# The mix's work spread over layers 1 to 5 of a six-layer graph kernel, with some start-up pieces issued later

**Trace summary.** The page is one execution under the profiler, slowest core; times in us unless marked ns, Lnnn a source line. Parts: engine busy times, 40 slices in busy tenths (PEclk is TensorE's granted clock), DMA queues, the critical chain, the costliest instruction groups (busy, mean ns, idle before and its releaser), DMA issues.

```text
span 4148.2 us, 69338 instructions
## 1 busy us (share of the span) xinstructions
PE 3749.0 (90%) x26358; PEld 2041.1 (49%) x26358; DVE 2084.4 (50%) x6774; ACT 1414.9 (34%) x2665; POOL 2764.0 (67%) x2845
## 2 busy tenths in 40 slices
PE   2899999999899999998889988889888999999999
PEld 1455545444455454454444544445444465656656
DVE  9787766444373222543315323244211476767766
ACT  6555555100051000410003200032000367777777
POOL 5555555566665666666666666666666679999997
PEclk9999999999999999999999999999999999999999
DMA  6334341455425555355342555534344300000000
GB/s 209 129 110 139 111 169 69 160 172 170 140 94 177 198 192 170 111 178 188 125 145 102 178 176 170 172 107 148 128 142 149 134 11 12 20 21 11 20 10 14
DMA packets 203707, 506.19 MB, mean 122 GB/s; under 512 B 33860, under 2 KB 137872, under 8 KB 196848
## 3 DMA queue, kind: packets, MB, share of 16 engines
q1 hardware_dynamic: 120016, 273.74, 18.2%
q0 software_dynamic: 83360, 227.95, 18.2%
HBM read 412.08 MB, written 89.48 MB: 121 GB/s over the span
## 4 chain that ended last, share of the span: by engine, by line
PE 68%; issue 11%; DVE 10%; ACT 5%; another core or an unknown queue 2%; DMA 2%; POOL 2%; SPq 0%; POOLq 0%; ACTq 0%; DVEq 0%
PE bank L1153 41%; PE bank L2388 5%; PE bank L2371 5%; PE bank L1189 4%; PE bank L2356 4%; PE bank L1263 3%; PE bank L956 2%; DMA sg<-pieces_d,ssrc 2%; DVE ohk L755 1%; ACT h L2427 1%; DVE ohl L754 1%; ACT f L2428 1%; DVE zh L2134 1%; PE bank L2034 1%
## 5 line engine op out<-in xcount | busy, mean ns | idle before, releaser
L1153 PE MATMUL bank<-slab,pieces 128*128 128x510 fp8e4 (+1 forms) x9408 | 2386.7, 380 | 122.3 <-issue 110.8
L1487 POOL DMA_INDIRECT sg<-pieces_d,ssrc x1722 | 1646.9, 956 | 1062.1 <-PE bank L1189 526.1
L1153 PEld LDWEIGHTS bank<-slab,pieces 128*128 128x128 f16 (+1 forms) x9408 | 801.4, 97 | 841.5 <-issue 222.5
L1863 DVE TENSOR_SCALAR so<-iota,skey 128x57 f16<-128x57 f16 (+32 forms) x1722 | 373.5, 254 | 1127.1 <-PE bank L1189 985.2
L1392 ACT ACTIVATE z<-bank,prm,ct 128x510 f32<-128x510 f32 (+2 forms) x130 | 95.0, 750 | 1714.5 <-DVE st L1386 1159.9
L1189 PEld LDWEIGHTS bank<-so,sg 128*128 128x128 f16 x6888 | 425.4, 97 | 477.2 <-issue 115.9
L1189 PE MATMUL bank<-so,sg 128*128 128x57 f16 (+32 forms) x6888 | 472.1, 182 | 86.1 <-issue 72.6
L2646 POOL TENSOR_SCALAR btmp<-bob,rw 128x256 f32<-128x256 f32 (+1 forms) x343 | 394.3, 1149 | 33.5
L2427 ACT ACTIVATE h<-bank,fscale 128x512 f16<-128x512 f32 (+2 forms) x416 | 315.1, 758 | 187.7 <-PE bank L2371 187.4
L903 ACT ACTIVATE slab<-bank 128x490 fp8e4<-128x490 f32 x408 | 276.9, 691 | 182.6 <-PE bank L956 162.7
L2428 ACT ACTIVATE f<-bank,fscale 128x512 f32<-128x512 f32 (+2 forms) x416 | 316.3, 760 | 0.0
(11 more groups left out here) (350 smaller groups left out, 3527.4 us busy)
## 6 DMA issues: line engine op xcount, KB each, us to landing
slab<-slabs SPq DMA_DIRECT2D x40, 3123.8 KB
pieces_d<-pieces SPq DMA_DIRECT2D x60, 512.0 KB
sg<-pieces_d,ssrc POOLq DMA_INDIRECT x1722
slabs<-slab SPq DMA_DIRECT2D x8, 3123.8 KB
mx<-xnorm SPq DMA_DIRECT2D x24, 512.0 KB
ws<-L_ffn_W_dram SPq DMA_DIRECT2D x32, 256.0 KB
experts<-wp SPq DMA_DIRECT2D x24, 256.0 KB
xg<-x_dram SPq DMA_DIRECT2D x6, 896.0 KB, 8.0
```

What stands on the lines that cost most here:

```text
L1153: ins = pe.matmul(psD[half][:, 0:w], PC[:k, a, c:c + P], v[:k, a, :], start=(r == 0), stop=(r == 97))
L1487: pool.indirect_dma_start(out=SG[j % RINGS][:, :], out_offset=None, in_=d_H[:, :], in_offset=bass.IndirectOffsetOnAxis(ap=SI[:, j:j + 1], ...
L1863: dve.tensor_scalar(SO[j % RINGS][:, 0:w], iota[:, 0:w], SK[:, j:j + 1], None, ALU.is_equal).then_inc(s_soh, 1)
```

**Old kernel.**

| | before |
|---|---|
| time, median of 3 runs | 4157.14 us |
| lowest and highest | 4152.02, 4159.27 us |
| the profiled execution's own time | 4152.03 us |
| its span in the trace | 4148.2 us |
| mean granted TensorE clock | 0.993 |
| TensorE matmuls busy | 3749.0 us (90%) |
| VectorE busy | 2084.4 us (50%) |
| ScalarE busy | 1414.9 us (34%) |
| GpSimd busy | 2764.0 us (67%) |
| moved by DMA | 506.19 MB |

**Reference program.**

```python
N_NODES = 6250; N_EDGES = 100000; DIM = 256
xn = _layernorm(x)

def gnn(h):                       # 6 layers
    for layer in range(6):
        z = h + segment_sum(h[src], dst, num_segments=n)
        z = relu(_batchnorm(z @ W1[layer] + b1[layer], g1[layer], be1[layer]))
        z = _batchnorm(z @ W2[layer] + b2[layer], g2[layer], be2[layer])
        h = z if layer == 5 else relu(z)
    return h

def mix(x):                       # 8 heads of 32 channels
    q = heads(x)
    k, v = _layernorm(q, kln_weight, kln_bias), _layernorm(q, vln_weight, vln_bias)
    kv = einsum('bhnd,bhne->bhde', k, v) / N
    return merge(einsum('bhnd,bhde->bhne', q, kv)) + x

x = x + gnn(xn) + mix(xn)
def ffn(x):
    w = softmax(mean(x) @ Wr + br)
    h = relu(_bn(einsum('bfd,edh->bfeh', x, W1) + b1))
    h = relu(_bn(einsum('bfeh,ehk->bfek', h, W2) + b2))
    return einsum('bfed,fe->bfd', einsum('bfeh,ehd->bfed', h, Wo) + bo, w)
return x + ffn(_layernorm(x))
```

**Modification.** In the start phase the low pieces of units 5, 6 and 7 are formed after the first slab instead of between its windows, and the keys of rows 4 and 5 are moved into layer 0 (row 6 was there already and moves by some steps). Layer 0's gathers begin at step 112 instead of 60. The mix's sums over the first 4 groups of tiles come late in layer 1, the other 9 in layer 2, with the half sums kept in between; the outputs are spread over layers 3, 4 and 5 (16, 16 and 17 tiles). The experts' weights are gone through and split in layer 1. Waits at the layers' begins and weight preparation follow these places.

```diff
@@ -112,6 +112,12 @@
 W_STEPS_SLOW = (0, 30, 150, 270, 280, 290, 300)
 
 
+
+
+GRAM_FIRST = 4
+MIX_OUT = (0, 16, 32, NT)
+
+
 def side_work(l):
 
     todo = {}
@@ -123,59 +129,69 @@
         for t in range(NDC - 1):
             for i in range(CWIN):
                 add(STEPS * t + 1.9 * i, "window", CWIN * (t + 1) + i)
-        add(11, "keys", 5)
-        add(15, "bits", 6)
-        add(91, "keys", 6)
+        add(0, "bits", 4)
+        add(2, "bits", 5)
+        add(38, "keys", 4)
+        add(40, "bits", 6)
+        add(72, "keys", 5)
+        add(106, "keys", 6)
         add(STEPS * (NDC - 1) + 60, "flag_sum")
         add(STEPS * (NDC - 1) + 130, "flag_end")
-        g0, g1 = 60, STEPS * NDC - 100
+        g0, g1 = 112, STEPS * NDC - 100
     else:
         for j in range(NPAIR):
             add(0.7 * max(0, j - 4), "y", j)
         g0, g1 = 75, STEPS * NDC - 36
     if l == 1:
-        add(110, "mix_setup")
-        add(112, "mix_load", 0)
-        add(114, "mix_load", 1)
-        for g in range(13):
-            at_ = 100 + 100 * g
-            if 1 <= g < 12:
-                add(at_ + 2, "mix_load", g + 1)
-            add(at_ + 4, "mix_norm", g)
-            add(at_ + 104, "mix_gram", g)
-        add(1430, "kv_a")
-        add(1480, "kv_b")
-        add(1510, "fold")
+        add(80, "mix_setup")
+        for j in range(4):
+            add(82, "wp_load", j)
+        for j in range(24):
+            add(120 + 20 * j, "wmax", j)
+            if j + 4 < 24:
+                add(126 + 20 * j, "wp_load", j + 4)
+        add(310, "fold")
+        for i, name in enumerate(("wmax_end", "over_a", "over_b", "over_c", "wscale", "bound1", "small")):
+            add(620 + 20 * i, name, 0)
+        for i, name in enumerate(("over_a", "over_b", "over_c", "bound2")):
+            add(770 + 20 * i, name, 1)
+        for i, name in enumerate(("over_a", "over_b", "over_c", "bound3")):
+            add(870 + 20 * i, name, 2)
+        for j in range(4):
+            add(640, "wp_load", 24 + j)
+        for j in range(24):
+            add(724 + 14 * j, "wsplit", j)
+            if j + 4 < 24:
+                add(730 + 14 * j, "wp_load", 24 + j + 4)
+        norms, pitch = range(GRAM_FIRST), 100
+        g_at = 1130
     if l == 2:
-        add(150, "mixo_load", 0)
-        add(151, "mixo_load", 1)
-        for a in range(NT):
-            g = 180 + 27 * a
+        norms, pitch = range(GRAM_FIRST, 13), 148
+        g_at = 120
+    if l in (1, 2):
+        for u, g in enumerate(norms):
+            if u == 0:
+                add(g_at - 44, "mix_load", g)
+                add(g_at - 42, "mix_load", g + 1)
+            elif g + 1 in norms:
+                add(g_at + pitch * u - 2, "mix_load", g + 1)
+            add(g_at + pitch * u, "mix_norm", g)
+            add(g_at + pitch * u + 98, "mix_gram", g)
+        if l == 1:
+            add(1546, "kv_half")
+        else:
+            add(1440, "kv_a")
+            add(1490, "kv_b")
+    if l >= 3:
+        first, last = MIX_OUT[l - 3], MIX_OUT[l - 2]
+        add(76, "mixo_load", first // 4)
+        add(78, "mixo_load", first // 4 + 1)
+        for a in range(first, last):
+            g = 120 + (1360 / (last - first)) * (a - first)
             add(g, "mixo_a", a)
             add(g + 14, "mixo_b", a)
-            if a % 4 == 3 and a // 4 + 2 < 13:
+            if a % 4 == 3 and 4 * (a // 4 + 2) < last:
                 add(g + 15, "mixo_load", a // 4 + 2)
-    if l == 3:
-        add(108, "wp_setup")
-        for j in range(4):
-            add(110, "wp_load", j)
-        for j in range(24):
-            add(160 + 24 * j, "wmax", j)
-            if j + 4 < 24:
-                add(166 + 24 * j, "wp_load", j + 4)
-        for i, name in enumerate(("wmax_end", "over_a", "over_b", "over_c", "wscale", "bound1", "small")):
-            add(760 + 20 * i, name, 0)
-        for i, name in enumerate(("over_a", "over_b", "over_c", "bound2")):
-            add(900 + 20 * i, name, 1)
-        for i, name in enumerate(("over_a", "over_b", "over_c", "bound3")):
-            add(1040 + 20 * i, name, 2)
-    if l == 4:
-        for j in range(4):
-            add(110, "wp_load", 24 + j)
-        for j in range(24):
-            add(160 + 48 * j, "wsplit", j)
-            if j + 4 < 24:
-                add(170 + 48 * j, "wp_load", 24 + j + 4)
     add(max(0, g0 - 40), "fetch_first")
...
@@ -209,8 +225,8 @@
     if l == 0:
         first = [(4 + 0.6 * g, ("weights", 0, j)) for j, g in enumerate(W_STEPS)]
         return first + [(STEPS + 50, ("norms",))] + prep(1, STEPS + 60, False) + prep(2, STEPS + 300, False)
-    late = prep(2 * l + 1, STEPS + 60, l == 1)
-    return late + (prep(2 * l + 2, STEPS + 400, l == 1) if l + 1 < L else [])
+    late = prep(2 * l + 1, STEPS + 60, l == 2)
+    return late + (prep(2 * l + 2, STEPS + 400, l == 2) if l + 1 < L else [])
 
 
...
@@ -875,15 +891,15 @@
             if u > 1:
                 dve_ln_stats(u)
             dve_ln_chain(u, lambda: dve_window(next(windows)))
-            dve_ln_low(u - 1)
-            if u >= 3:
+            if u <= 5:
+                dve_ln_low(u - 1)
+            if 3 <= u <= 5:
                 dve_key_bits(u - 2)
-        for _ in range(8):
-            dve_window(next(windows))
-        dve_ln_low(7)
         for w in windows:
             dve_window(w)
         dve_slab_self(0)
+        for u in range(5, 8):
+            dve_ln_low(u)
 
 
...
@@ -937,7 +953,7 @@
             act_ln_apply(u)
             if u <= 3:
                 act_turned_slots(u - 1)
-            if u >= 4:
+            if 4 <= u <= 6:
                 act_turned_keys(u - 3)
         for w in range(7 * LINKS, CWIN + 8):
...
@@ -1244,14 +1260,16 @@
                     pe.wait_ge(s_zlo[1], 2 * NSC)
                 elif i >= 2:
                     pe.wait_ge(s_gev, gemm_count(l - 1, 1, NG2 - 1, i - 2))
-                elif l == 2 and i == 0:
-                    pe.wait_ge(s_gsb, 1)
                 elif l == 2:
+                    pe.wait_ge(s_od, 6)
+                    if i == 0:
+                        pe.wait_ge(s_gsb, 1)
+                elif l == 3 and i == 0:
+                    pe.wait_ge(s_gsb, 2)
+                elif l == 3:
                     pe.wait_ge(s_kvr, 2)
-                elif l == 3:
-                    pe.wait_ge(s_mo, NT - i)
-                elif l == 4:
-                    pe.wait_ge(s_od, 6)
+                else:
+                    pe.wait_ge(s_mo, MIX_OUT[l - 3])
                 g = y_group(i)
                 c, w = YG[g]
...
@@ -1269,7 +1287,8 @@
                 for a, k in gram_rows(i):
                     for h in range(2):
                         ins = pe.matmul(psT[0][:, 129 * h:129 * h + 129], mu[:k, a % 4, h, 0:P], mu[:k, a % 4, h, :],
-                                        start=(a == 0 and h == 0), stop=(a == NT - 1), skip_group_check=True)
+                                        start=(a in (0, 4 * GRAM_FIRST) and h == 0),
+                                      stop=(a in (4 * GRAM_FIRST - 1, NT - 1)), skip_group_check=True)
                 ins.then_inc(s_gram, 1)
             elif kind == "kv_b":
                 pe.wait_ge(s_diag, 1)
@@ -1452,8 +1471,8 @@
                 if i:
                     act.wait_ge(s_gram, i)
                 act.activation(msq[:k, 0:n, :], mxc[:k, 0:n, :], ACT.Square).then_inc(s_sq, 1)
-            elif kind == "kv_a":
-                act.wait_ge(s_gram, 13)
+            elif kind == "kv_half":
+                act.wait_ge(s_gram, GRAM_FIRST)
                 act.activation(gsb[:, :, :], psT[0][:, 0:258].rearrange("p (h c) -> p h c", h=2),
                                ACT.Copy).then_inc(s_gsb, 1)
...
@@ -1535,6 +1554,10 @@
                 n, k = mseg(i)
                 if i >= 2:
                     sp.wait_ge(s_xc, i - 1)
+                elif i == 0:
+                    sp.wait_ge(s_wsp, 24)
+                    for j in range(3):
+                        sp.wait_ge(s_wst[j], 16 * 8)
                 sp.dma_start(mx[i % 2][:k, 0:n, :], mrows(d_XN, i)).then_inc(s_mload[i % 2], 16)
             elif kind == "mixo_load":
...
@@ -1708,6 +1727,10 @@
 
     def dve_kv_a():
         dve.wait_ge(s_gsb, 1)
+        dve.wait_ge(s_gram, 13)
+        dve.tensor_tensor(gsb[:, :, :], gsb[:, :, :], psT[0][:, 0:258].rearrange("p (h c) -> p h c", h=2),
+                          ALU.add).then_inc(s_gsb, 1)
+        dve.wait_ge(s_gsb, 2)
         dve.tensor_scalar(diag[:, 0, :], ident, gsb[:, 0, P:P + 1], None, ALU.mult)
         dve.tensor_scalar(diag[:, 1, :], ident, gsb[:, 1, P:P + 1], None, ALU.mult).then_inc(s_diag, 1)
...
```

More of the change, by code:

```diff
@@ L1553, in sp_layer @@
                 sp.dma_start(mrows(d_M, g), xb(g)[:k, 0:n, :]).then_inc(s_mst[g % 2], 16)
[L1554 to L1557, removed]
             elif kind == "wp_load":
@@ L1739, in dve_fold @@
     def dve_fold():
+        dve.wait_ge(s_par, 16 * 7)
         for q in range(2):
@@ L1905, in dve_layer @@
```

(21 more changed lines are left out.)

**Outcome.** About level: a run takes 0.38% more time than it did.

The changed kernel took 4171.12 us (median of 10 runs, 4163.78 to 4176.85) beside 4155.85 us of the kernel before (11 runs on the same chip). The ratio is 1.0038, 95% interval 1.0029 to 1.0048: slower by 0.38%, some 16 us, where 4145 us had been forecast.

A forecast was written before the change was run, and what follows sets the result against it. TensorE was taken to bound the kernel nearly everywhere except the first 120 us, where VectorE is busiest. Sum: 4157 - 7 (start) - 7 (layer 1) + 2 (more transfers) = 4145 us, between 4125 and 4162 in 8 of 10 cases.

The forecast's parts named there:

- I put the start at 7 us less: Start phase: moving low pieces of three units and two rows of keys off VectorE there saves 7 us.
- should not be waited for: Low pieces formed behind the first slab: TensorE reaches tile 35 only after 70 dense products, so no wait for them.
- Only layer 1 stands out: Layer 1, at 536 us: nine of thirteen groups of sums leave it, worth perhaps 7 us; 2 us come back elsewhere.
- should vanish in such gaps: Layers 3 to 5: the mix's outputs, some 7 us in each, cost nothing, hidden in TensorE gaps no other engine ends.
- Layer 2 gave nothing back: Layer 2: it already carries its 20 us of mix outputs for nothing, so nothing is gained when they leave.
- The way to slower: Weight loads share layer 1 with slabs, or gaps grow: layers 3 to 5 pay 20 us; 4170 us, chance of slower 0.10.

**Why the prediction was wrong.**

**The main cause of the slowdown** is the part of the change at the start and in layer 0. Alone it made the kernel 0.28% slower (4163.5 beside 4152.5 us), while the mix's part alone made it 0.09% slower with an interval that reaches to nothing. In the start's part it is two placements. Layer 0's gathers from step 112 to 1468, alone, cost 0.22% (9 us). The scan of the first weights, which VectorE now reaches before they have landed, costs about 0.15% (6 us), as the changed kernel's ratio fell from 1.0038 to 1.0023 when it was put later, with intervals that still touch. With the scan put later and the gathers ended at step 1520 instead of 1468, the changed kernel's ratio was 0.9994 (0.9985 to 1.0003): the loss is gone, and no gain clear of noise is there. The terms do not close to the last microsecond: the start's 0.22% gained, 0.22% and 0.15% lost and 0.09% of the mix's part make 0.24% of the 0.38% measured. Each term is uncertain by about 0.1%, and the rest is not assigned.

**"I put the start at 7 us less": right as a stretch, wrong as a term of the sum.** The first dense product came 9.2 us sooner. But the sum took this for a gain of the whole. The step that failed is that the low pieces, formed behind the first slab, "should not be waited for". TensorE does not wait for them, but SyncE does: it stores them ahead of the slab and of the first weights' load. In the changed kernel it waited 33.3 us for the first of the moved pieces, until 113.1 us, issued 2.6 MB of stores up to 120.2 us, and issued the weights' load at 121.2 us, as late as before (120.8 us), though the slab was complete 9 us sooner. So the engines came earlier and the weights did not, and VectorE's wait for them grew from 3.4 to 11.2 us. TensorE then waited 10.6 us in one piece, and its clock was at half for 10 us from the middle of that wait on. The run with the later scan puts the wait's cost at about 6 us; that the moved pieces held the load is read from the traces, and no run puts their stores elsewhere.

**The gathers' new begin was left out of the sum.** It stood in the diff as one number, 60 to 112, and no price was given to it. It was the largest single term measured, 9 us, and ending the gathers at step 1520 instead of 1468 took 0.29% (12 us) off the changed kernel with the later scan. The first explanation, that gathers leave early steps where TensorE has room, was refuted: moved by the same 52 steps at the old pace they gave 0.9992. The late begin together with the closer pace (4.73 instead of 4.91 steps each) lost 0.22% (1.0010 to 1.0033). The closer pace from the old begin gave 1.0006 (0.9997 to 1.0015), which excludes neither no loss nor half of that one, so whether the two must come together is not shown. What the closer gathers collide with is open.

**"Only layer 1 stands out", worth 7 us: wrong.** The 536 us against 522 us came from windows that were not cut at the same point of each layer. From first dense product to first dense product layers 1 to 4 took 525.8, 528.0, 523.2 and 524.5 us before, so layer 1 did not stand out. With nine of thirteen groups of sums gone from it, and the experts' weights in it, its second half took 10 us more in the changed kernel and 6 us more in the kernel with the mix's part alone. In both, TensorE waited 5.6 to 5.7 us for evictions behind a mix group on VectorE, and half clock cost 8.5 and 5.1 us, beside none before. With the mix groups of layer 1 put 12 steps later, behind the chunk's end, the wait was gone and the half took 278.1 us, where the changed kernel with the later scan took 284.8 us on the same chip. The ratio stayed (1.0010 beside 1.0009, each uncertain by 0.1%), so what the wait costs the whole kernel is not shown.

**Outputs spread over layers 3 to 5 "should vanish in such gaps": right.** Layers 3 and 4 took 523.2 and 524.5 us before and 522.9 and 524.0 us after, layer 5 with the experts 1338.3 and 1337.4 us, with TensorE busy 2.5 and 6.7 us more in layers 3 and 4 and the gaps at the dense products' line in layer 3 down from 32.0 to 22.5 us. Layer 2 gave nothing back when its outputs left (528.0 us in both), as had been said.

**The way to slower** that had been named, gaps that grow with what is added, gave nearly the measured time (4170 us beside 4171.12) by luck: in it layers 3 to 5 pay 20 us, and they paid nothing.

**What to carry to other kernels.**

Work that is moved behind a stretch is waited for not only by the engine that computes with it: a transfer that stores it can stand, in the issuing engine's order, ahead of transfers that others need. Before the gain of a shorter stretch is put into the sum, list what each engine next waits for, what issues that transfer, and what stands ahead of it there. A number in a schedule that spreads work over steps is a term like any other, and the only price that can be trusted for it is a run with that number alone. Cut stages at the same instruction in each before comparing their lengths.

**What the runs showed of the hardware.**

- A wait of TensorE of 10.6 us (125.5 to 136.1 us) went with half clock from 130 to 140 us, 4 us past its end, and half clock came again for 6.8 us at 157 us. The kernel before had one such stretch of 6.8 us there, at 145 us.
- SyncE held a slab's store and the load behind it for stores that stood ahead of them: the slab was complete at 111.1 us and its store was issued at 120.25 us, after 33.3 us of waiting for pieces that were formed late.
- A layer carried nearly 7 us of extra TensorE work for nothing: layer 4 with 6.7 us more of busy time took 0.5 us less. Of layer 3's 52 us of idle time in the changed kernel, 36.6 us are gaps that no engine or transfer of the profile ended (22.5 us at the dense products' line, 14.1 us at the gathers'); what makes them is not known.
- Layer 2 had 13.6 us more of half clock in the changed kernel and took 528.0 us in both. That does not show half clock to be free, as the layer's work was not the same.
- The kernel before took 4121 us on some chips and 4153 to 4157 us on others, 0.8% apart, which is more than any effect told of here. Only ratios taken on one chip could be used.
